# Attention over a dense adjacency matrix: TensorE's loop of eight pairs of passes written out as sixteen passes

## The chip, the cores and the metric

The kernel runs on one core of one Trainium2 chip. The metric is the device time of one execution in microseconds (us), the median of several runs. The core has five engines that run their own instruction streams and meet only at semaphores: TensorE (PE in the profile, with PEld for its weight loads), VectorE (DVE), ScalarE (ACT), GpSimd (POOL) and SyncE (SP), which here only issues DMAs. "xq" names such as SPq or PEq are the engines' sequencers.

## The reference

The program is one layer of a graph network with 3327 nodes and 256 features, and after it a product-key expert layer. What the change touches is the attention over the graph:

```python
h = (x @ W_w.T + W_b).reshape(Bn, H, D)                 # H = 8 heads of D = 32
s_src = jnp.einsum('bhd,d->bh', h, a_src)
s_dst = jnp.einsum('bhd,d->bh', h, a_dst)
e = jax.nn.leaky_relu(s_src[:, None, :] + s_dst[None, :, :], negative_slope=0.2)
e = jnp.where(adj[:, :, None] == 0, jnp.float32(-1000000000.0), e)
attn = jax.nn.softmax(e, axis=1)
h_prime = jnp.einsum('ijh,jhd->ihd', attn, h).reshape(Bn, H * D)
return jax.nn.elu(h_prime)
```

`adj` is 3327 x 3327, with about one percent of ones. After the attention come a residual addition, a layernorm, and the expert layer (queries, two top-16 selections of keys, their combination, a gated sum over experts), whose result is added again.

## The kernel before, in words

The program is a row of blocks, one after the other, with a barrier of all engines between two of them: `project` (the product with the weights), `adjacency` (the adjacency matrix is transposed to bytes in SBUF, `adjT`), `attention`, `residual` together with `router_weights`, and `experts`. The change is in TensorE's part of `attention` alone.

The nodes are padded to 26 tiles of 128. Because leaky_relu has two slopes, exp(e) of a pair (i, j) is one of two products of a factor of i and a factor of j, and a sign decides which. So `attention` needs no exponential of a 3327 x 3327 matrix: it needs, for each head, a mask (the sign of the sum, and the adjacency bit) times a matrix of prepared values.

A **pass** is one head and one half of the target nodes (13 tiles, `HT`): 8 heads x 2 halves = 16 passes (`PASSES`). Passes with an even number work on set 0 of the buffers and of the PSUM accumulators, passes with an odd number on set 1 (`s`). Each pass is cut into 13 **units** (`NU`) of two source tiles (`UNIT = 2`). For a unit:

- The sign mask is made by ScalarE (L591, two ACTIVATE Sign of 128 x 1664) for 8 of the 13 units, and by VectorE (L629, two TENSOR_SCALAR) for 5 of them (`by_act`). ScalarE's masks (`g_amask`) have 4 buffers, VectorE's (their storage lies in `xd`) have 2. A mask may be written once TensorE has freed the buffer's last unit (semaphore `g_free`).
- VectorE ANDs the mask with the adjacency bytes (L646 for ScalarE's masks, L649 for its own), and raises `g_ready`.
- TensorE waits for `g_ready` (the helper `hold`, L58 to L62) and runs 2 x 13 x 2 = 52 matmuls (L683), each with its own weight load: the mask's 128 x 128 tile is the weight, 66 columns of `xo` move. The last one raises `g_free`.

At the start of a pass TensorE also waits for that pass's loads (`g_in0` or `g_in1`, L674) and for the accumulators to be read out (`g_evac`, L676). VectorE reads the accumulators of pass p out and combines them in four parts (L610, L614, L619, L623) at units 1 to 4 of pass p + 1. SyncE issues the loads of pass p + 2 (L562 to L564: 832 KB, 858 KB and 13 KB) as soon as TensorE has freed the last unit of pass p.

Each engine walks through its work with a hardware loop (`Fori`) whose body is two passes, one for each set of buffers. TensorE's is L670 to L686: 8 rounds of 26 units, 1352 matmuls in a body. Semaphore targets inside a body depend on the round, so they are computed in a register.

Of the kernel before, what the change touches and what calls it, by code (L numbers as in the profile page):

```python
# [28 lines left out]
PASSES = 2 * H  # L29
# [28 lines left out]
def hold(eng, sem, value):  # L58


    eng.wait_ge(sem, value)
    eng.nop(nofuse=True)  # L62
# [461 lines left out]
def attention(nc, scratch_u, scratch_x, keep):  # L524


    with ExitStack() as ctx:
# [18 lines left out]
        loaded = [sem("g_in0"), sem("g_in1")]  # L546
        signs, made, ready, free, evac, step = (sem("g_signs"), sem("g_made"), sem("g_ready"), sem("g_free"), sem("g_evac"), sem("g_step"))


        NU = T // UNIT  # L550
# [7 lines left out]
        with nc.Block() as block:  # L558
            @block.sync
            def _(sp):  # L560
                def load(p, h, s):
                    sp.dma_start(ub[s], scratch_u[bass.ds(p, 1), :].partition_broadcast(P)).then_inc(loaded[s], 16)  # L562
                    sp.dma_start(xo[s].rearrange("p n t c -> p (n t c)"), scratch_x[bass.ds(h, 1)].rearrange("a p n t c -> p (a n t c)")).then_inc(loaded[s], 16)
                    sp.dma_start(nv[s][:], keep.negv[:, bass.ds(h, 1), :].rearrange("p a t -> p (a t)")).then_inc(loaded[s], 16)  # L564

                def turn(p, h, s):

                    sp.wait_ge(free, CREDIT + NU * (p - 1))
                    load(p, h, s)
                for s in range(2):  # L570
                    load(s, s, s)
                with sp.Fori(1, H // 2) as q:
                    for s in range(2):
                        turn(2 * q + s, 2 * q + s, s)
                with sp.Fori(0, H // 2) as q:
                    for s in range(2):
                        turn(H + 2 * q + s, 2 * q + s, s)
# [87 lines left out]
            @block.tensor  # L665
            def _(pe):
                t_ = nc.tensor
                pe.nop().then_inc(free, CREDIT)
                pe.nop().then_inc(evac, 4)
                with pe.Fori(0, PASSES // 2) as r:  # L670
                    for n in range(2 * NU):
                        s, j = n // NU, n % NU
                        if j == 0:
                            pe.wait_ge(loaded[s], 48 * (r + 1))  # L674

                            pe.wait_ge(evac, 2 * (2 * r + s) + 2)  # L676
                        hold(pe, ready, 2 * NU * r + n + 1)
                        for c in range(UNIT):
                            col = UNIT * j + c
                            for it in range(HT):  # L680
                                b, at = it // PER, it % PER
                                for part in range(2):
                                    last = t_.matmul(acc[s][:, b, at * XA:(at + 1) * XA], buf[n][:, c, it * P:(it + 1) * P],  # L683
                                                     xo[s][:, :, col, part * HA:(part + 1) * HA], start=(col == 0 and at == 0 and part == 0),
                                                     stop=(col == T - 1 and part == 1), skip_group_check=True)
                        last.then_inc(free, 1)  # L686
# [1069 lines left out]
```

## Time and profile before

| | us |
|---|---|
| median of 3 runs | 1840.61 (1836.89 to 1841.17) |
| the profiled execution, its own time | 1834.8 |
| its span on the core | 1833.1 |

Shares of the span in which an engine is busy: DVE 81%, PE 72%, PEld 59%, ACT 47%, POOL 25%. These are averages over stages with different limits. `attention` stands between about 335 and 783 us of the span: its first matmul starts at 347.28 us, and its last group of matmuls starts at 778.32 us and takes 1.76 us.

Busy time says how long instructions of an engine ran. The idle time before an instruction is put down to what ended it: another engine's instruction, a DMA, or "issue", which is time in which the engine waited for nothing that the profile shows. The timeline merges equal instructions in a row into one line; the number in brackets is the idle time ahead of that line.

### The profile page before, as it was taken

Reading aid. Unit: us, or ns where it says so; the run is one execution under the profiler, and the core shown is the slowest. Engines: PE = TensorE matmul, PEld = TensorE weight load, DVE = VectorE, ACT = ScalarE, POOL = GpSimd, SP = SyncE. Lnnn points to the kernel's source line nnn. Section 1 sums busy time; section 2 is a strip of 40 time slices with the busy share of each in tenths; the row PEclk is TensorE's granted clock in tenths of the full one; section 3 lists DMA queues with packets and bytes.
Section 4 is the critical chain, followed back from the end, with each engine's and each line's share of the span. In section 5 each row is a group of like instructions: output and inputs, shape, how many; then the busy total and the mean of one; then the engine's idle time right before and its main releaser. Section 6 shows DMA issues by size and latency. Waiting matters only on the chain.

```text
span 1833.1 us, 56022 instructions
## 1 busy us (share of the span) xinstructions
PE 1319.8 (72%) x20515; PEld 1078.3 (59%) x20515; DVE 1492.4 (81%) x6211; ACT 863.0 (47%) x1311; POOL 462.6 (25%) x834
## 2 busy tenths in 40 slices
PE   3849999678888778911687668669678669668635
PEld 2537777578887778910344447447457546546534
DVE  5764444489888889868589999999999999999973
ACT  1510000599998999813434254344344335335112
POOL 0222222000000000070025344345335335335330
PEclk9969999889888889965566787777778778779567
DMA  4146565122121222041000000000000000000000
GB/s 119 58 138 106 98 108 97 78 80 75 47 80 47 76 80 80 4 127 57 31 1 1 2 12 12 1 12 12 7 6 12 12 1 12 12 1 12 12 1 18
DMA packets 36455, 79.96 MB, mean 44 GB/s; under 512 B 7530, under 2 KB 26653, under 8 KB 36124
## 3 DMA queue, kind: packets, MB, share of 16 engines
q1 hardware_dynamic: 27688, 53.34, 8.3%
q0 software_dynamic: 3744, 22.14, 6.9%
q10 hardware_dynamic: 4820, 1.85, 0.4%
q8 instruction: 119, 1.95, 0.4%
q14 instruction: 84, 0.69, 0.1%
HBM read 85.29 MB, written 13.95 MB: 54 GB/s over the span
## 4 chain that ended last, share of the span: by engine, by line
DVE 25%; PE 11%; POOL 6%; issue 5%; ACT 3%; DVEq 0%; POOLq 0%; DMA 0%; ACTq 0%
DVE f_oa L1523 5%; PE f_psb L1296 3%; DVE f_idx L1467 3%; DVE f_zr L1456 2%; DVE f_idx L1462 2%; PE f_pss L1205 2%; DVE f_top L1460 2%; PE f_psb L1286 2%; DVE f_top L1452 2%; POOL f_ecand L1617 2%; POOL f_cand L1617 2%; DVE f_wob L1520 2%; DVE f_ob L1521 2%; DVE f_ob L1519 1%; ACT f_qT L1345 1%
## 5 line engine op out<-in xcount | busy, mean ns | idle before, releaser
L591 ACT ACTIVATE g_amask<-yT,g_nv 128x1664 fp8e4<-128x1664 f32 x256 | 403.7, 1669 | 37.6 <-PE g_acc L683 27.3
L683 PE MATMUL g_acc<-xd,g_amask 128*128 128x66 f16 x6656 | 240.9, 200 | 86.4 <-DVE g_amask L646 36.1
L683 PEld LDWEIGHTS g_acc<-xd,g_amask 128*128 128x128 fp8e4 x6656 | 230.3, 101 | 91.5 <-issue 91.5
L1286 PE MATMUL f_psb<-f_wob,f_oa 92*128 92x32 f16 x1664 | 92.5, 188 | 187.9 <-DVE f_oa L1523 177.0
L1286 PEld LDWEIGHTS f_psb<-f_wob,f_oa 92*128 92x128 f16 x1664 | 90.0, 104 | 191.7 <-DVE f_oa L1523 179.7
L629 DVE TENSOR_SCALAR xd<-yT,g_nv 128x1664 fp8e4<-128x1664 f32 x160 | 166.2, 1081 | 37.6 <-PE g_acc L683 37.6
L469 DVE TENSOR_SCALAR a_col<-a_pst 128x1024 uint8<-128x1024 bf16 x104 | 99.2, 1017 | 108.2 <-PE a_pst L498 108.2
L505 PE MATMUL a_psd<-xd,a_col 128*128 128x264 f16 x1352 | 159.2, 276 | 0.0
L646 DVE SCALAR_TENSOR_TENSOR g_amask<-g_amask,adjT 128x832 uint32<-128x832 uint32 x128 | 130.6, 1020 | 27.6 <-ACT g_amask L591 25.8
L683 PE MATMUL g_acc<-xd 128*128 128x66 f16 x4160 | 143.5, 195 | 0.0
L505 PEld LDWEIGHTS a_psd<-xd,a_col 128*128 128x128 fp8e4 x1352 | 127.9, 95 | 25.4
L683 PEld LDWEIGHTS g_acc<-xd 128*128 128x128 fp8e4 x4160 | 135.8, 99 | 0.0
L482 ACT ACTIVATE a_raw<-a_psd 128x264 f32<-128x264 f32 x52 | 17.5, 388 | 207.2 <-PE a_psd L505 207.2
L739 POOL TENSOR_SCALAR r_flag<-adjd 128x208 f32<-128x208 f32 x1 | 0.9, 935 | 450.1 <-POOLq L558 450.1
L1296 PE MATMUL f_psb<-upb,f_hh 128*128 128x256 f32 x416 | 114.0, 441 | 0.0
L1467 DVE FIND_INDEX8 f_idx<-f_top,f_zr 128x8 uint16<-128x128 f32 x416 | 111.3, 288 | 0.0
L1462 DVE FIND_INDEX8 f_idx<-f_top,f_z 128x8 uint16<-128x128 f32 x416 | 111.2, 288 | 0.0
L1456 DVE MATCH_REPLACE8 f_zr<-f_top,f_z 128x128 f32<-128x128 f32 x416 | 110.4, 278 | 0.1
L68 PE MATMUL f_psq<-yT,wqT 128*128 (+1 forms) x624 | 89.6, 287 | 29.0 <-ACT f_qq L1345 25.5
L1296 PEld LDWEIGHTS f_psb<-upb,f_hh 128*128 128x128 f32 x416 | 93.2, 228 | 15.9
L1376 ACT ACTIVATE f_res<-f_psb 128x256 f32<-128x256 f32 x26 | 10.0, 383 | 188.6 <-PE f_psb L1296 188.6
L1369 ACT ACTIVATE f_z<-f_psz 128x512 f32<-128x512 f32 x104 | 62.1, 597 | 74.3 <-PE f_psz L1231 74.3
(254 smaller groups left out, 3091.0 us busy)
## 6 DMA issues: line engine op xcount, KB each, us to landing
yT<-in_adj POOLq DMA_DIRECT2D x25, 831.8 KB, 7.2
xd<-scratch_x SPq DMA_DIRECT2D x16, 858.0 KB, 5.9
yT<-scratch_u SPq DMA_DIRECT2D x16, 832.0 KB, 4.5
scratch_x<-p_xb SPq DMA_DIRECT2D x8, 429.0 KB, 2.5
scratch_x<-xd SPq DMA_DIRECT2D x8, 429.0 KB, 2.6
f_x<-scratch_x SPq DMA_DIRECT2D x26, 128.0 KB, 2.4
out<-f_x SPq DMA_DIRECT2D x25, 128.0 KB, 1.7
p_xs<-in_x SPq DMA_DIRECT2D x3, 768.0 KB, 8.3
```

The lines of the kernel that those rows point to most:

```text
L469: v.tensor_scalar(col[s][:, g0:g0 + w, :].rearrange("p a b -> p (a b)"), ps_t[n][:, 0:w * P], 0.0, 64.0, ALU.not_equal, ALU.mult).then_inc ...
L505: last = t_.matmul(ps_d[s][k][:, 0:8 * HA], col[s][:, j, :].bitcast(FP8), xd[:, 4 * k:4 * k + 4, j, :], start=j == 0, stop=j == T - 1)
L591: ins = s_.activation(buf[n][:, c, :], ub[s], ACT.Sign, bias=nv[s][:, UNIT * j + c:UNIT * j + c + 1], scale=-1.0, saturate=False)
L629: ins = v.tensor_scalar(buf[n][:, c, :], ub[s], nv[s][:, UNIT * j + c:UNIT * j + c + 1], 2.0, ALU.is_gt, ALU.mult, saturate=False)
L646: v.scalar_tensor_tensor(bits, bits, 1, edges, ALU.logical_shift_right, ALU.bitwise_and).then_inc(ready, 1)
L683: last = t_.matmul(acc[s][:, b, at * XA:(at + 1) * XA], buf[n][:, c, it * P:(it + 1) * P], xo[s][:, :, col, part * HA:(part + 1) * HA], st ...
L1286: last = t_.matmul(bank[:].rearrange("p (b m g) -> p b m g", b=EB, g=QUAD)[:, :, m, :], oa[:, at // QUAD].rearrange("p a g -> p (a g)"), w ...
L1296: last = t_.matmul(ps_b[1 + t][:, 0:D], hh[:, t, b, :], k.up[:, b, :], start=b == 0, stop=b == EB - 1)
L1456: v.match_replace(zq(u, s, n), hi(u, n), zz(u, s, n), LOW).then_inc(S_["tstep"], 1)
L1462: last = v.max_index(idx[:, u, n, 0:8], hi(u, n), zz(u, s, n))
L1467: last = v.max_index(idx[:, u, n, 8:16], lo(u, n), zq(u, s, n))
L1523: last = v.tensor_scalar(oa[:, :, a, :], ea[:].rearrange("p (m g) -> p m g", g=QUAD), float(a), None, ALU.is_equal)
```

## The change

TensorE's loop over 8 rounds of two passes is written out: 16 passes in a row in the program, with no loop. Order, operands, buffers and semaphores of the matmuls stay as they are, and every semaphore target becomes a constant.

```diff
-                with pe.Fori(0, PASSES // 2) as r:
-                    for n in range(2 * NU):
-                        s, j = n // NU, n % NU
+                for p in range(PASSES):
+                    s = p % 2
+                    for j in range(NU):
+                        n = s * NU + j
                         if j == 0:
-                            pe.wait_ge(loaded[s], 48 * (r + 1))
-
-                            pe.wait_ge(evac, 2 * (2 * r + s) + 2)
-                        hold(pe, ready, 2 * NU * r + n + 1)
+                            pe.wait_ge(loaded[s], 48 * (p // 2 + 1))
+
+                            pe.wait_ge(evac, 2 * p + 2)
+                        hold(pe, ready, NU * p + j + 1)
                         for c in range(UNIT):
                             col = UNIT * j + c
                             for it in range(HT):
```

First place: TensorE, the entry into the attention and its first unit. `g_in0` and `g_in1` are the loads of the two sets, `g_evac` the read-out accumulators, `g_ready` the finished masks. Before:

```order
L665 UNCONDITIONAL_BRANCH [waits barrier_Pool_Activation_PE_DVE_SP_release]
L670 UNCONDITIONAL_BRANCH
L670 ISA
L676 ISA [waits g_in0]
L61 ISA [waits g_evac]
L683 MATMUL g_acc<-xd,g_amask 128x66 [waits g_ready]
L683 MATMUL g_acc<-xd,g_amask 128x66 x51
```

After:

```order
L665 UNCONDITIONAL_BRANCH [waits barrier_Pool_Activation_PE_DVE_SP_release]
L684 MATMUL g_acc<-xd,g_amask 128x66 [waits g_ready,g_in0,g_evac]
L684 MATMUL g_acc<-xd,g_amask 128x66 x51
L684 MATMUL g_acc<-xd,g_amask 128x66 [waits g_ready]
L684 MATMUL g_acc<-xd,g_amask 128x66 x51
```

The instructions that set up the loop and its registers are gone, and the three waits stand ahead of the first matmul with constants.

Second place: TensorE, the last unit of the second pass, where the loop's body ends, and what follows. Before, the branch goes back to the body's first unit seven times and then falls through to the block's end:

```order
L61 REGISTER_ALU
L683 MATMUL g_acc<-xd 128x66 [waits g_ready]
L683 MATMUL g_acc<-xd 128x66 x51
L670 REGISTER_ALU
L670 COMPARE_AND_BRANCH
L558 UNCONDITIONAL_BRANCH
```

After, the third pass stands there:

```order
L684 MATMUL g_acc<-xd 128x66 [waits g_ready]
L684 MATMUL g_acc<-xd 128x66 x51
L684 MATMUL g_acc<-xd,g_amask 128x66 [waits g_ready,g_in0,g_evac]
L684 MATMUL g_acc<-xd,g_amask 128x66 x51
L684 MATMUL g_acc<-xd,g_amask 128x66 [waits g_ready]
```

The branch is gone, and so is the REGISTER_ALU that stood ahead of each unit. The streams of the other four engines are the same, instruction by instruction.

## Rows read from the trace of the kernel before

**Rows 1.** The page: the span and the busy time of each engine

```profile
span 1833.1 us, 56022 instructions
...
PE 1319.8 (72%) x20515; PEld 1078.3 (59%) x20515; DVE 1492.4 (81%) x6211; ACT 863.0 (47%) x1311; POOL 462.6 (25%) x834
```

**Rows 2.** Waits between 335 and 783 us: engine, line, releaser; total, times, longest

```profile
DVE xd L629 <- PE g_acc L683: 37.6, 7, 6.3
...
ACT g_amask L591 <- PE g_acc L683: 27.3, 7, 5.2
```

**Rows 3.** Timeline of PE: start, length, line, work, idle time before it

```profile
450.90 1.76 PE L683 MATMUL g_acc<-xd 128*128 128x66 f16 x52
456.43 1.86 PE L683 MATMUL g_acc<-xd,g_amask 128*128 128x66 f16 x31 [3.76 <-DVE xd L614]
461.88 4.17 PE L683 MATMUL g_acc<-xd,g_amask 128*128 128x66 f16 x73 [3.58 <-issue]
...
470.75 1.78 PE L683 MATMUL g_acc<-xd 128*128 128x66 f16 x52
472.36 1.77 PE L683 MATMUL g_acc<-xd,g_amask 128*128 128x66 f16 x52
...
483.62 3.38 PE L683 MATMUL g_acc<-xd,g_amask 128*128 128x66 f16 x104
...
490.92 0.96 PE L683 MATMUL g_acc<-xd,g_amask 128*128 128x66 f16 x26 [0.69 <-DVE g_amask L646]
492.84 1.28 PE L683 MATMUL g_acc<-xd,g_amask 128*128 128x66 f16 x26 [0.96 <-issue]
```

**Rows 4.** Timeline of ACT, 320 to 800 us

```profile
342.77 63.03 ACT L591 ACTIVATE g_amask<-yT,g_nv 128x1664 fp8e4<-128x1664 f32 x40 [10.31 <-DMA g_nv<-negv]
408.60 50.45 ACT L591 ACTIVATE g_amask<-yT,g_nv 128x1664 fp8e4<-128x1664 f32 x32 [2.79 <-PE g_acc L683]
463.29 50.46 ACT L591 ACTIVATE g_amask<-yT,g_nv 128x1664 fp8e4<-128x1664 f32 x32 [4.24 <-PE g_acc L683]
...
735.79 37.93 ACT L591 ACTIVATE g_amask<-yT,g_nv 128x1664 fp8e4<-128x1664 f32 x24 [2.51 <-PE g_acc L683]
```

**Rows 5.** Timeline of DVE: two waits for TensorE, one round apart

```profile
413.14 2.08 DVE L629 TENSOR_SCALAR xd<-yT,g_nv 128x1664 fp8e4<-128x1664 f32 x2 [4.46 <-PE g_acc L683]
467.80 2.08 DVE L629 TENSOR_SCALAR xd<-yT,g_nv 128x1664 fp8e4<-128x1664 f32 x2 [5.87 <-PE g_acc L683]
```

**Rows 6.** DMA packets by queue from 465 to 484 us: packets, MB, share

```profile
q8 instruction: 5, 0.08, 1.9%
```

**Rows 7.** Timeline of SP: the loads' issue in the middle of a round

```profile
483.96 0.34 SPq L562 DMA_DIRECT2D yT<-scratch_u  x1
```

**Rows 8.** DMA from 484.6 to 490.4 us: no q8 row is among its queues

```profile
q1 hardware_dynamic: 422, 1.74, 86.3%
```

**Rows 9.** DMA from 490.4 to 490.7 us

```profile
q8 instruction: 1, 0.02, 20.0%
```

**Rows 10.** Windows: length, busy of each engine (instructions), PEclk, DMA share, GB/s

```profile
347.00:399.00 52.00, 44.62 (x1352) 43.67 (x1352) 48.89 (x55) 52.00 (x34) 0.00 (x0) 0.97 0.11 37
456.00:512.00 56.00, 46.55 (x1353) 46.16 (x1354) 50.12 (x61) 51.76 (x33) 0.00 (x0) 0.87 0.20 70
```

**Rows 11.** PE: attention's first and last groups, before the first jump, the last jump

```profile
347.28 2.92 PE L683 MATMUL g_acc<-xd,g_amask 128*128 128x66 f16 x52 [15.61 <-DVE g_amask L646]
...
396.85 1.76 PE L683 MATMUL g_acc<-xd 128*128 128x66 f16 x52
...
730.02 1.86 PE L683 MATMUL g_acc<-xd,g_amask 128*128 128x66 f16 x31 [3.61 <-DVE xd L614]
734.38 4.17 PE L683 MATMUL g_acc<-xd,g_amask 128*128 128x66 f16 x73 [2.50 <-issue]
...
778.32 1.76 PE L683 MATMUL g_acc<-xd 128*128 128x66 f16 x52
```

**Rows 12.** PE, the longest second stall

```profile
572.32 3.68 PE L683 MATMUL g_acc<-xd,g_amask 128*128 128x66 f16 x73 [4.97 <-issue]
```

## The prediction

> **What bounds the kernel now.** I began with the page [rows 1]: 1833.1 us of span, in an execution that took 1834.8 us. The shares say little, since the change touches one stage, the attention. There I asked first who waits for whom [rows 2]. ScalarE waits 7 times for TensorE, 27.3 us in all, and VectorE 7 times, 37.6 us in all. The loop runs 8 rounds, so it jumps back 7 times: the same count.
>
> The timeline of PE shows where [rows 3]. A round starts at 456.43 us, after 3.76 us of idle time. The profile puts that down to VectorE's L614, but 31 matmuls later TensorE stops again for 3.58 us with "issue" as the reason, in the middle of a unit whose mask was ready. No semaphore stands inside a unit, so this second stop can only be the engine's own: the next instructions weren't there. The first stop stands at the jump in every round. At the other boundary of two passes, in the middle of the round at 483.62 us, the same waits on loads and read-out accumulators stand and TensorE doesn't pause at all [rows 3]; and L676 asks only for the pass before last, whose L614 ran a pass earlier. So I take the first stop for the same thing as the second. All 7 jumps look alike; the last has 3.61 and 2.50 us [rows 11], and the longest second stop is 4.97 us [rows 12].
>
> ScalarE's timeline [rows 4] tells what this costs. It works in stretches of 32 ACTIVATEs, one round's number, and a stretch takes 50.46 us without a pause; between two stretches stands one wait for TensorE, 2.79, 4.24, ... 2.51 us. VectorE goes from 413.14 to 467.80 us [rows 5], 54.66 us a round, of which it waits 5.87, so its own work is 48.79 us. TensorE itself needs 26 units x 1.61 us (from one unit's start to the next, 470.75 to 472.36 [rows 3]) = 41.9 us. So a round takes 54.7 us now, and without the stops it would be ScalarE's 50.46, then VectorE's 48.79, then TensorE's 41.9.
>
> **The jump, and why it costs.** The body is 1352 matmuls, each a weight load and a matmul, so some 2700 instructions. Between 465 and 484 us, at TensorE's full speed, 5 packets of the instruction queue q8 pass, 0.08 MB [rows 6]: one of 16 KB for each 3.8 us, which at 31 ns for a matmul with its weight load (1.61 / 52) is about 125 matmuls. I call that a block; a round has 10.8 of them. So TensorE's code is being brought in all the time, in the loop as well; its body is not kept. A straight stream is brought in ahead of need and TensorE shows no stop in it (465 to 484 us: units every 1.61 us). At a jump the stream breaks: one wait for the target, and one for what follows it.
>
> The Trainium skill says this too (Runtime: NRT & Kernel Launch, section Instruction fetch mechanics): TensorE's instruction memory holds 2048 instructions, refilled in blocks of 256, and a taken branch to something outside it stalls for a fetch, whereas the crossing of a block boundary in straight code is mostly hidden. By that rule the change takes away the whole of the seven stalls and adds nothing. The trace agrees on the jump; on "hidden" it agrees only between loads, as the next part shows.
>
> **What the change removes.** Seven pairs of stops. TensorE's idle time is not what counts, but what of it reaches the engine that bounds the stage. ScalarE worked without a pause before the first jump, from 342.77 us on (63.03 us for 40 ACTIVATEs), though TensorE stood waiting at several places, and in every other round for 50.45 us. Its only losses are the 7 waits, 27.3 us. Without them it would finish 27.3 us earlier, and what follows its last mask (VectorE's AND, the last two units, the four combining steps, the barrier) is the same work. The other way round: from the first matmul at 347.28 to the end of the last group at 780.08 [rows 11] is 432.8 us. The first round lasts until 398.61 us, where the last unit ahead of the first jump ends [rows 11], or 51.3 us, and seven rounds of 50.46 us follow: 404.5 us, 28.3 less. The two agree within 1 us. The second is the ideal; I take the first, **-27.3 us**.
>
> The register instruction ahead of each unit goes as well (208 of them). It is hidden behind the wait for the mask: in a paced round TensorE waits for masks anyway, since it needs 41.9 of 50.46 us. I count it as nothing; were every one of them worth 0.05 us of TensorE's time, that is 1.3 us a round, still below the slack of 8.5 us. The setup at the entry is hidden too: TensorE waits 15.61 us there for its first mask [rows 11].
>
> TensorE's clock: in the first round, with no jump, the granted clock is 0.97, in a round with one 0.87 [rows 10]; of the two levels (1.2 and 2.4 GHz) that is more time at the lower one after the stops. So the change may also give back a little of TensorE's time. It bounds nothing here: nothing counted.
>
> **What the change adds.** TensorE's whole attention becomes one stream of 10,816 matmuls, some 86 blocks. The loop brings in its body each round as well, so there isn't more traffic. But each fetch must now keep up at places where it didn't matter before, and this is where I see a cost. SyncE issues a pass's loads at 483.96 us [rows 7]. From 484.6 to 490.4 us the data queue fills the DMA engines (86.3%), and no instruction packet starts [rows 8]; one starts at once when the load is done [rows 9]. TensorE stops at the end of a block 0.96 us for it and goes on at 492.84 us [rows 3], 8.9 us after the load's issue. A block lasts 50.46 / 10.8 = 4.7 us at ScalarE's pace, so a fetch that is wanted early in a load comes some 4 to 5 us late, one wanted at its end not at all.
>
> There are 14 such loads in the stage. What a late fetch costs, from both sides: nothing, as at the loads in the middle of a round (an issue stop of 0.96 us in the row shown, the longest of its six, and not one wait of ScalarE there); or as much as the worst second stop, 4.97 us [rows 12]. What ScalarE absorbs of a stop can be read off: at the jump of 456.43 us TensorE stood 3.76 + 3.58 = 7.34 us and ScalarE waited 4.24, so 3.1 us were absorbed; at that of 730.02 us it was 3.61 + 2.50 - 2.51 = 3.6 us. So the worst case costs 4.97 - 3.35 = 1.6 us a load, 14 x 1.6 = 22 us; the best case nothing, and not less, since the loads are as long as now. In the new stream the block boundaries fall at another place in each pass (676 matmuls are 5.4 blocks), so it is a mixture. With the lateness spread evenly from 0 to 4.97 us a third of the loads exceeds 3.35 us, by 0.8 us on average: 14 x 0.33 x 0.8 = 3.7 us. The rows in the middle of a round are nearer to it than this, since TensorE comes to a load with its masks full and not from another stop. I take **+2 us**, and keep 0 and 22.
>
> The Trainium skill has a rule on the same point (Trainium Kernel Development and Optimization, section Key Constraints): DMAs of all queues run on the same 16 engines and interleave. By interleaving an instruction packet would pass between data packets after a fraction of a microsecond, and the sum would be the full -27.3 us. The row shows no packet in 5.8 us; by it the sum is -25.3 us.
>
> **Sum.** -27.3 + 2 = -25.3 us: 1834.8 - 25.3 = 1809.5 us for the profiled execution. The runs' median, 1840.61 us, is 5.8 us above that execution, so for the median I say 1840.6 - 25.3 = **1815 us**. After the attention nothing else moves: the other streams are the same, and from 783 us on all begins behind the same barrier.
>
> **Rivals.**
> - *Late fetches eat much of the gain.* Loads delay a fetch in nearly every pass by 4 us or more, and since TensorE catches up only at the rate at which code arrives, one stop runs into the next. For it: the q8 packet waits for the whole load [rows 8, 9]. Against it: TensorE has 8.5 us of slack a round. Price 8 to 22 us: saving 5.5 to 19, time 1822 to 1835, middle 1827.
> - *VectorE or the stops' other cause takes over: no change.* If the idle time before 456.43 us really is VectorE's L614, as the page says, or VectorE turns out to need over 54 us in a round, only a few us go. Against: VectorE's work is 48.79 us, L614 was over before, and the second stop is named "issue". Time 1838.
> - *Slower: straight code arrives too slowly.* Its place is every block of the new stream, its price what a block takes to arrive above 4.7 us. The stage takes 432.8 us now for 86 blocks, so it becomes slower as soon as a block takes over 5.03 us on average. Between loads it takes 3.8 us [rows 6]. It comes to pass if the code is fetched only one block ahead, so that TensorE never makes up for a late one: 86 x 4.7 + 14 loads x 4 us = 460 us, +27 us, 1868. Against it: in the round shown TensorE made up for its stops, at 1.61 us a unit.
> - *Everything is hidden*, as by the rule on straight code. The full 27.3 or even 28.3 us: 1812 to 1813. It is at the near edge of my forecast, and I count it as part of it.
>
> **How the numbers follow.** Forecast (saving 20 to 29 us): 0.77, with its own range of 1811 to 1821. Late fetches: 0.13. No change: 0.05. Slower: 0.05. About 0.3% (5.5 us) is what a measurement can tell from no change. Faster by more than that: 0.77 and nearly all of 0.13, so 0.90; within it 0.05, slower 0.05. The range holds 8 in 10: below, the full saving and the runs' own spread of 4 us, 1810; above, into the late fetches, 1826.
>
> **What would show it.** In the changed kernel's profile there should be no idle pair of TensorE at the 7 old places, ScalarE should have hardly any wait for L683's successor (0 to 4 us in place of 27.3), VectorE's 37.6 us should shrink below 12 us and in part turn into waits for ScalarE, and the last matmul should end near 755 us. "Issue" stops of 1 to 4 us should remain 6 to 9 us after loads' issues. I am wrong if ScalarE still waits for TensorE by more than 10 us, or if the stage goes down and a later one up.

## The result

| us | before | sixteen passes written out |
|---|---|---|
| median, first comparison (4 runs each) | 1838.75 | 1808.70 (1804.37 to 1814.90) |
| median, second comparison (5 runs, 15 of before) | 1837.98 | 1806.85 (1805.11 to 1813.27) |
| the profiled execution, its own time / span | 1834.8 / 1833.1 | 1810.69 / 1808.7 |
| attention: ScalarE's first mask to GpSimd's first instruction of the next block | 440.5 | 411.5 |

The ratio to the kernel before is 0.9841 (95% interval 0.9804 to 0.9878), and in the second comparison 0.9833 (0.9807 to 0.9859): faster by some 30 us, or 1.6 to 1.7%. I had forecast 1815 us, with 1810 to 1826 as the range. The mechanism was the forecast one; the size was not, and the measured median lies 1.3 us below the range. One of the ten executions of `body_1092` below ran at a granted clock of 0.546 and took 2138.05 us; its ratio leaves that one out.

The page of the changed kernel, to be read beside [rows 1]:

```profile
span 1808.7 us, 55789 instructions
...
PE 1307.9 (72%) x20515; PEld 1065.8 (59%) x20515; DVE 1494.1 (83%) x6211; ACT 862.2 (48%) x1311; POOL 461.6 (26%) x834
```

Its waits from 335 to 760 us (engine and line, releaser; total, times, longest), beside [rows 2]:

```profile
PE g_acc L684 <- DVE g_amask L646: 61.7, 60, 15.4
DVE g_amask L646 <- ACT g_amask L591: 30.1, 15, 23.2
ACT g_amask L591 <- DMA g_nv<-negv: 10.0, 1, 10.0
PE g_acc L684 <- issue: 8.9, 6, 1.8
```

The rows "ACT g_amask <- PE" and "DVE xd L629 <- PE" of [rows 2] are gone. TensorE now waits for masks, VectorE for ScalarE's masks (23.2 of its 30.1 us are the wait for the first one), and ScalarE for nobody after its first loads. ScalarE's timeline, beside [rows 4], says the same in one line:

```profile
343.76 402.87 ACT L591 ACTIVATE g_amask<-yT,g_nv 128x1664 fp8e4<-128x1664 f32 x256 [10.04 <-DMA g_nv<-negv]
```

All 256 ACTIVATEs run without a pause. TensorE's timeline where the first jump stood (the round's last unit at 397.85, the next round's first at 399.45), where a late fetch shows, and at the end, beside [rows 3, 11]:

```profile
397.85 1.76 PE L684 MATMUL g_acc<-xd 128*128 128x66 f16 x52
399.45 1.77 PE L684 MATMUL g_acc<-xd,g_amask 128*128 128x66 f16 x52
401.79 1.77 PE L684 MATMUL g_acc<-xd,g_amask 128*128 128x66 f16 x52 [0.57 <-DVE g_amask L646]
...
408.37 1.98 PE L684 MATMUL g_acc<-xd,g_amask 128*128 128x66 f16 x59 [1.81 <-issue]
```

```profile
750.27 1.77 PE L684 MATMUL g_acc<-xd 128*128 128x66 f16 x52
```

At the place of the old pair of stops there is no idle time. One stop of 1.81 us stands inside a unit and ends 8.6 us after a load's issue at 399.80 us: the late fetch. The window of the stage (length, busy of each engine, PEclk, DMA share, GB/s):

```profile
347.00:753.00 406.00, 348.26 (x10816) 341.48 (x10816) 392.16 (x461) 399.63 (x255) 0.00 (x0) 0.99 0.18 64
```

TensorE's granted clock is 0.99 over the whole stage, where single rounds before had 0.87 to 0.97 [rows 10].

### The profile page after: what moved, and what is told of

The parts are those of the page before. It is cut to its first block, busy times and chain, and to the rows that moved or that the text cites. A ratio compares the mean times of both kernels' runs of the same rounds, so it can differ in the third digit from the quotient of the medians.

```text
span 1808.7 us, 55789 instructions
## 1 busy us (share of the span) xinstructions
PE 1307.9 (72%) x20515; PEld 1065.8 (59%) x20515; DVE 1494.1 (83%) x6211; ACT 862.2 (48%) x1311; POOL 461.6 (26%) x834
## 4 chain that ended last, share of the span: by engine, by line
DVE 23%; PE 12%; POOL 7%; issue 5%; ACT 4%; DVEq 0%; POOLq 0%; DMA 0%; ACTq 0%
DVE f_oa L1524 5%; PE f_psb L1297 4%; PE f_pss L1206 3%; DVE f_idx L1468 2%; POOL f_ecand L1618 2%; POOL f_cand L1618 2%; PE f_psb L1287 2%; DVE f_zr L1457 2%; DVE f_idx L1463 2%; DVE f_wob L1521 2%; DVE f_ob L1522 2%; DVE f_top L1461 2%; DVE f_top L1453 1%; ACT f_qT L1346 1%; DVE f_ob L1520 1%
## 5 line engine op out<-in xcount | busy, mean ns | idle before, releaser
L684 PE MATMUL g_acc<-xd,g_amask 128*128 128x66 f16 x6656 | 226.9, 195 | 70.8 <-DVE g_amask L646 61.7
L684 PEld LDWEIGHTS g_acc<-xd,g_amask 128*128 128x128 fp8e4 x6656 | 215.8, 98 | 77.8 <-issue 77.5
L629 DVE TENSOR_SCALAR xd<-yT,g_nv 128x1664 fp8e4<-128x1664 f32 x160 | 166.1, 1080 | 0.0
L646 DVE SCALAR_TENSOR_TENSOR g_amask<-g_amask,adjT 128x832 uint32<-128x832 uint32 x128 | 130.8, 1022 | 34.3 <-ACT g_amask L591 30.1
```

The costliest lines, as they stand in the source:

```text
L629: ins = v.tensor_scalar(buf[n][:, c, :], ub[s], nv[s][:, UNIT * j + c:UNIT * j + c + 1], 2.0, ALU.is_gt, ALU.mult, saturate=False)
L646: v.scalar_tensor_tensor(bits, bits, 1, edges, ALU.logical_shift_right, ALU.bitwise_and).then_inc(ready, 1)
```

## The experiments

All times are compared with runs of the kernel before on the same chip (medians from 1837.88 to 1840.95 us). "Attention" is measured as in the table above, in one profiled execution of each kernel: 440.5 us in the kernel before, 411.5 with the passes written out. It repeats far better than the whole time: the written-out passes took 411.46, 411.45 and 411.61 us in three profiles (the first measurement, `again` and `straight_again`).

| run | ratio to before, 95% | median us | attention us | ScalarE waits for TensorE, us |
|---|---|---|---|---|
| again | 0.9833 (0.9807 to 0.9859) | 1806.85 | 411.4 | 0 |
| straight_again | 0.9840 (0.9816 to 0.9864) | 1810.46 | 411.6 | 0 |
| one_round_loops | 0.9823 (0.9798 to 0.9848) | 1806.23 | 411.4 | 0 |
| four_pass_body | 0.9877 (0.9849 to 0.9905) | 1818.56 | 424.0 | 11.6 |
| half_loop | 0.9825 (0.9793 to 0.9858) | 1805.74 | 410.2 | 0 |
| half_straight | 0.9817 (0.9789 to 0.9846) | 1803.48 | 410.4 | 0 |
| body_1092 | 0.9979 (0.9964 to 0.9994) | 1834.79 | 440.0 | 26.4 |
| loads_later | 0.9966 (0.9948 to 0.9984) | 1832.67 | 439.7 | 10.0 |
| loads_off_the_jump | 0.9931 (0.9908 to 0.9954) | 1830.43 | 434.4 | 17.9 |
| more_traffic | 0.9852 (0.9825 to 0.9880) | 1811.00 | 411.4 | 0 |
| heavy_traffic | 1.0007 (0.9984 to 1.0029) | 1838.71 | 439.5 | 23.4 |
| balanced_84 | 0.9838 (0.9814 to 0.9862) | 1812.71 | 414.8 | 8.9 |
| balanced_86 | 0.9891 (0.9875 to 0.9908) | 1819.60 | 419.1 | 15.6 |
| walks_82 | 0.9800 (0.9773 to 0.9826) | 1801.96 | 406.2 | 0 |

### The changed kernel again

No edit (`again`, and `straight_again` beside the balanced kernels below).

> The sixteen written-out passes once more, beside fresh runs of the kernel before. Theory A (the gain is ScalarE's lost 27.3 us and nothing else; my late-fetch term of 2 us should have been 0): the attention again about 28 us shorter, ScalarE never waits for TensorE, time 27 to 29 us under the kernel before, ratio 0.984 to 0.9855. Theory B (late fetches do cost, and the first measurement was a lucky draw of the run-to-run spread): 23 to 26 us under it, ratio 0.986 to 0.9875.

> The sixteen written-out passes for comparison on the same chip: ratio to the kernel before 0.982 to 0.985, ScalarE without a wait for TensorE, attention 411.4 us from ScalarE's first ACTIVATE to the start of the next block.

Theory A holds for the stage: 411.4 and 411.6 us, ScalarE without a wait for TensorE in either. The ratios, 0.9833 and 0.9840, lean to theory A, the first even beyond its 0.984 to 0.9855. Alone they hardly exclude theory B: the intervals end at 0.9859 and 0.9864, and B began at 0.986. The stage decides.

### Is it the jump, or the registers?

```diff
-                with pe.Fori(0, PASSES // 2) as r:
+                for r0 in range(PASSES // 2):
+                    with pe.Fori(r0, r0 + 1) as r:
```

> Eight loops of one round each, in a row: every loop instruction and every register-computed target of the kernel before is kept, but nothing jumps back, since each loop runs once. Jump theory (the stops are TensorE waiting for code after a backward jump): same as the written-out passes, no pair of stops, ScalarE waits 0 us, about 28 us under the kernel before. Register theory (the registers, branches and the targets computed at run time cost the time): same as the kernel before, within 5 us.

The same stage as the written-out kernel, to 0.1 us. But this kernel keeps less than I expected of it. The pages of `one_round_loops`, of `four_pass_body` (next) and of the kernel pair further down, `half_loop` and `half_straight`, count these instructions:

```profile
span 1803.5 us, 55813 instructions
span 1822.9 us, 56014 instructions
span 1804.4 us, 45206 instructions
span 1801.1 us, 44973 instructions
```

The kernel before had 56022 [rows 1], the written-out one 55789. `one_round_loops` has only 24 more than the written-out one, three for each of its eight loops, so the 208 register instructions ahead of the units are not in it: with one round, the targets became constants. It shows that the entries and ends of loops cost nothing. The register theory has to be judged by the two kernels that keep the 208. `four_pass_body` has 8 instructions fewer than the kernel before and is 16.5 us faster in the attention; `half_loop` has 233 more than `half_straight`, just as the kernel before has 233 more than the written-out one, and the same attention (410.2 and 410.4 us). What cost was going back.

```diff
-                with pe.Fori(0, PASSES // 2) as r:
-                    for n in range(2 * NU):
+                with pe.Fori(0, PASSES // 4) as r:
+                    for m in range(4 * NU):
+                        n = m % (2 * NU)
...
-                        hold(pe, ready, 2 * NU * r + n + 1)
+                        hold(pe, ready, 4 * NU * r + m + 1)
```

> A loop of four rounds over a body of four passes: 3 jumps back in place of 7, with everything else as in the kernel before. Jump theory: 3 pairs of stops, ScalarE waits 3 x 3.9 = 12 us, about 16 us under the kernel before (4/7 of the gain). Register theory: same as the kernel before. If the length of the body alone were what hurts (more code, more fetches): slower than the kernel before.

Three pairs of stops, 11.6 us of ScalarE's waits (12 expected) and 16.5 us off the attention (16 expected; by the medians it is 19 us). A body twice as long is better, since it jumps less often. TensorE at the first of the three jumps:

```profile
448.72 1.76 PE L684 MATMUL g_acc<-xd 128*128 128x66 f16 x52
454.07 1.12 PE L684 MATMUL g_acc<-xd,g_amask 128*128 128x66 f16 x31 [3.58 <-DVE xd L649]
460.77 4.17 PE L684 MATMUL g_acc<-xd,g_amask 128*128 128x66 f16 x73 [5.59 <-issue]
```

The same 31 matmuls stand between the two stops, and the first stop is again put down to VectorE, but here to L649, where the kernel before had L614 [rows 3]. And at the first jump of the kernel before, the first stop has no name of another engine at all:

```profile
401.86 1.86 PE L683 MATMUL g_acc<-xd,g_amask 128*128 128x66 f16 x31 [3.25 <-issue]
```

The name changes with whatever VectorE was doing; the place is the jump's.

### Is it any jump, or a jump to code that is no longer there?

`half_loop` (a loop, as before) and `half_straight` (written out) leave out the second of each two matmuls; `body_1092` leaves it out in the last ten of the 26 units. The cut below shows the changed line alone; the flag `stop` of the last matmul moves along.

```diff
-                                for part in range(2):
+                                for part in range(1):                      # half_loop, half_straight
+                                for part in range(2 if n < 16 else 1):     # body_1092
```

> The loop of the kernel before with only the first of each two matmuls (the second half of the prepared values is left out): a body of 676 matmuls, some 1400 instructions. Jump theory in its full form (a jump stops TensorE because its target has to be brought in again, the body being longer than what TensorE holds): this body is held, so no instruction packets pass after the first round, no stops at the seven jumps, ScalarE waits 0 us, and the attention lasts as long as in the written-out kernel, 403 us of ScalarE plus a tail that is 1 to 2 us shorter. Rival (a jump back costs TensorE 3 us and more whatever its target): first stops of 3 us remain at the seven places; ScalarE, with TensorE's half load, absorbs most, but the stops are to be seen.

> The sixteen written-out passes with only the first of each two matmuls (the second half of the prepared values is left out). TensorE runs a unit in 0.8 us. Theory: bound by ScalarE as before, same time as half_loop within 3 us; some 43 instruction packets pass. Rival (straight code has a cost of its own that the full kernel hides): slower than half_loop by 5 us or more.

> The loop of the kernel before, where the last ten of the 26 units leave out each second matmul: a body of 1092 matmuls, some 2240 instructions. If what TensorE holds is 2048 instructions: the body does not fit, packets pass in every round, the seven pairs of stops stand as before, ScalarE waits 20 to 27 us. Rival (it holds more, and only the full body of 2760 is too long): no stops, ScalarE waits 0 us, like the written-out kernel.

This pair is the sharpest of the study. Instruction packets from 355 to 745 us, first of `half_loop`, then of `half_straight`, and from 345 to 750 us of `body_1092` (packets, MB, share):

```profile
q8 instruction: 5, 0.08, 0.1%
```

```profile
q8 instruction: 42, 0.69, 0.7%
```

```profile
q8 instruction: 81, 1.33, 1.4%
```

and `half_loop` at its first jump, the last two units of a round and the first two of the next:

```profile
393.77 0.97 PE L683 MATMUL g_acc<-xd,g_amask 128*128 128x66 f16 x26 [1.96 <-DVE g_amask L646]
394.71 0.96 PE L683 MATMUL g_acc<-xd 128*128 128x66 f16 x26
396.17 0.96 PE L683 MATMUL g_acc<-xd,g_amask 128*128 128x66 f16 x26 [0.50 <-DVE g_amask L646]
399.32 1.53 PE L683 MATMUL g_acc<-xd,g_amask 128*128 128x66 f16 x26 [2.18 <-DVE g_amask L646]
```

A loop of 676 matmuls brings in no code after its first round (the last of its five packets passes between 395 and 396 us), and the jump costs nothing that shows: the whole attention has no stop of TensorE with "issue" as its reason. With 1092 matmuls code comes in round after round and the stops are back at full size, although TensorE has less to do than in the kernel before:

```profile
447.78 1.62 PE L683 MATMUL g_acc<-xd 128*128 128x66 f16 x26
452.32 1.12 PE L683 MATMUL g_acc<-xd,g_amask 128*128 128x66 f16 x31 [2.92 <-issue]
458.06 4.18 PE L683 MATMUL g_acc<-xd,g_amask 128*128 128x66 f16 x73 [4.62 <-issue]
```

Here all seven first stops have "issue" as their reason. So the limit lies between 676 and 1092 matmuls with their weight loads (some 1400 and 2240 instructions). The Trainium skill (Runtime: NRT & Kernel Launch, section Instruction fetch mechanics) puts it at 2048 instructions; both runs agree with that, and none narrows it further.

### How much of the stops is the loads' doing?

```diff
-                    sp.wait_ge(free, CREDIT + NU * (p - 1))
+                    sp.wait_ge(free, CREDIT + NU * (p - 1) + 5)        # loads_later
+                    sp.wait_ge(free, CREDIT + NU * (p - 1) + 3 * s)    # loads_off_the_jump
```

The comments name the kernel that has the line.

> The loop of the kernel before, with each pass's loads issued five units later, so that they don't fall on the jump. Load theory (half of the stops at the jump is the data load that holds up the second block of code): the first stop stays 3.2 to 3.8 us, the second falls from 2.5 to 5.0 us to about 2, ScalarE's waits from 27.3 to about 14 us, 12 to 15 us under the kernel before. Pure jump theory (the loads play no part): stops and waits as before, same time within 3 us.

The first stops are 3.2 to 4.0 us and the second 0.6 to 1.7, near what the load theory says; the time is not (5 us under the kernel before by the medians, 12 to 15 expected): I had not reckoned that ScalarE, which works ahead of TensorE, would want the late loads. Its waits in this kernel, between 335 and 790 us:

```profile
ACT g_amask L591 <- DMA g_nv<-negv: 26.2, 7, 10.0
...
ACT g_amask L591 <- PE g_acc L683: 10.0, 9, 3.1
```

Of the 26.2 us 10.0 are the entry's, as always; 16.2 are new and stand in the place of the 17.3 us taken from TensorE's account. The attention stays at 439.7 us. The medians are 0.3% apart, which the attention does not show.

> The loop of the kernel before, where only the loads that fall on the jump are issued three units later. loads_later showed the second stops shrink but ScalarE waiting for its loads instead. Load theory: first stops 3.0 to 3.8 us, no second stop above 2.5 us, ScalarE waits for TensorE 8 to 14 us in all and for loads under 3 us, so 13 to 18 us under the kernel before. Rival (whatever a load no longer delays, something else does): within 5 us of the kernel before.

This time the loads came in time (1.1 us of new waits). One jump of it:

```profile
449.57 1.77 PE L683 MATMUL g_acc<-xd 128*128 128x66 f16 x52
454.54 1.86 PE L683 MATMUL g_acc<-xd,g_amask 128*128 128x66 f16 x31 [3.21 <-DVE xd L614]
457.51 3.90 PE L683 MATMUL g_acc<-xd,g_amask 128*128 128x66 f16 x73 [1.11 <-issue]
```

The first stop is unchanged, the second is 1.11 us in place of 3.58. ScalarE's waits for TensorE fall from 27.3 to 17.9 us (8 to 14 expected). The attention falls by 6.1 us and the median by 10.5, where I had expected 13 to 18: new stops of up to 2.4 us appear in the middle of units some microseconds later. So with the load out of the way of the second block a third of ScalarE's waits went (9.4 of 27.3 us), and a fifth of what the whole change gains in the attention. How much of the rest is the jump's own isn't shown, since the new stops are in it too.

### Can late fetches cost anything in straight code?

Behind each pass's loads one (`more_traffic`) or four (`heavy_traffic`) transfers of 858 KB go from memory to memory. The cut is `heavy_traffic`'s; the buffer `junk` and one wait for the copies at the stage's end are new too.

```diff
                     load(p, h, s)
+                    for c in range(4):
+                        sp.dma_start(junk[c, bass.ds(p, 1)], scratch_x[bass.ds(h, 1)]).then_inc(junked, 16)
```

> The sixteen written-out passes, with one more transfer of 858 KB from memory to memory behind each pass's loads. Queue theory (an instruction packet waits until the data ahead of it on the DMA engines is through): the window in which no packet starts grows from 6 to 9 us or more, stops in the middle of units grow from 2 to 3.6 us to 5 us and more, and ScalarE, which absorbs about 3.4 us, starts to wait: 10 to 40 us in all, time 10 to 40 us above the written-out kernel. Rival (TensorE's slack of 8.5 us a round absorbs any late packet): stops to be seen, ScalarE waits 0 us, same time.

The rival won: stops in the middle of units of up to 3.6 us, and no wait of ScalarE, attention 411.4 us.

> The sixteen written-out passes with four more transfers of 858 KB from memory to memory behind each pass's loads, so that the DMA engines are taken for some 15 us of each 25 us. If an instruction packet waits in proportion to the traffic ahead of it: stops in the middle of units of 6 us and more, ScalarE waits 20 us or more in all, attention over 425 us (411.4 without the traffic). If packets get through a filled queue after a bounded time (more_traffic, where packets passed 3.4 us before the burst's end): stops stay below 5 us, ScalarE waits under 8 us in all, attention 411 to 420 us.

Neither side was right. The stops stay short: the longest is 3.98 us before the matmuls at 624.51 us. But there are 27 of them. The waits of `heavy_traffic`:

```profile
PE g_acc L689 <- issue: 57.8, 27, 4.0
DVE xd L634 <- PE g_acc L689: 32.4, 24, 3.7
ACT g_amask L596 <- PE g_acc L689: 23.4, 17, 3.0
```

TensorE's 57.8 us of missing code use up its slack, ScalarE waits 17 times, and the attention is 28 us longer: the whole gain of the change is gone, at ratio 1.0007. So my rival "straight code arrives too slowly" is a real mechanism of this kernel. One transfer more did not bring it about, four did; where between them it begins was not measured. Over the stage the DMA engines are busy 18% of the time in the written-out kernel, 26% in `more_traffic` and 49% in `heavy_traffic`.

### Is ScalarE the bound now, and can its share be moved?

> Built on the written-out passes: ScalarE's and VectorE's walks written out too, VectorE makes 84 of the 208 sign masks in place of 80, and the last two combining steps of each pass go to GpSimd. ScalarE theory (the attention is now bound by ScalarE's 402.9 us): ScalarE has 248 ACTIVATEs, 248 x 1.577 = 391 us, VectorE 16 x 1.2 = 19 us less combining and 8 us more masks, so the attention shrinks by 10 to 12 us against the written-out kernel. Rival (VectorE, which in the written-out kernel waits for ScalarE only 30 us with 23 of them at the start, becomes the bound, or GpSimd slows it down): 0 to 5 us, or slower.

> The same with 86 masks for VectorE. ScalarE's work is 244 x 1.577 = 385 us, VectorE's about 383: if both ran without waiting, 16 to 18 us less than the written-out kernel; with some waiting between them I expect 12 to 15 us. Rival: VectorE bound, no better than balanced_84.

Of the edit the cut shows the number of masks and GpSimd's two steps; the written-out walks are left out of it.

```diff
+        UNITS, BY_DVE_ALL = PASSES * NU, 84
+        by_act = [not (u + 1) * BY_DVE_ALL // UNITS > u * BY_DVE_ALL // UNITS for u in range(UNITS)]
...
+            @block.gpsimd
...
+                    g_.tensor_tensor(comb[1], comb[1], bc(ch, HA), ALU.mult).then_inc(pooled, 1)
...
+                    g_.tensor_tensor(at, comb[0], comb[1], ALU.add).then_inc(pooled, 1)
```

Both missed: the attention grew to 414.8 and 419.1 us. In `balanced_84` ScalarE's own stretches came down to 391.3 us, as expected; but it waited 8.9 us for TensorE, and behind its last mask stood 14.6 us of other work in place of 8.6. VectorE, which makes or ANDs every mask, had become the engine that holds the stage. VectorE's timeline of `balanced_84`, away from GpSimd's work and beside it, and GpSimd's own:

```profile
440.32 2.08 DVE L620 TENSOR_SCALAR xd<-yT,g_nv 128x1664 fp8e4<-128x1664 f32 x2
442.31 1.02 DVE L635 SCALAR_TENSOR_TENSOR g_amask<-g_amask,adjT 128x832 uint32<-128x832 uint32 x1
...
454.43 2.73 DVE L620 TENSOR_SCALAR xd<-yT,g_nv 128x1664 fp8e4<-128x1664 f32 x2
457.08 1.76 DVE L635 SCALAR_TENSOR_TENSOR g_amask<-g_amask,adjT 128x832 uint32<-128x832 uint32 x1
```

```profile
454.66 1.61 POOL L651 TENSOR_TENSOR xd<-xd,c_all 128x429 f32<-128x429 f32 x1 [21.82 <-DVE xd L613]
456.42 1.53 POOL L655 TENSOR_TENSOR adjd<-xd 128x429 f32<-128x429 f32 x1
...
756.95 0.90 POOL L651 TENSOR_TENSOR xd<-xd,c_all 128x429 f32<-128x429 f32 x1 [19.87 <-DVE xd L613]
757.99 0.94 POOL L655 TENSOR_TENSOR adjd<-xd 128x429 f32<-128x429 f32 x1
```

While GpSimd runs its two steps, VectorE's pair of masks takes 2.73 us for 2.08, and the AND 1.76 for 1.02: 1.39 us lost in this pass, for the 1.2 us (two steps of 0.60) that it was spared. GpSimd is slowed as well: its last two steps, with VectorE idle, take 0.90 and 0.94 us. Over the stage 15 pairs of masks and 7 ANDs of VectorE are longer in this way, some 20 us in all (summed from its timeline), against 18 us spared in 15 passes; and four more masks cost it 4 x 2.08 = 8.3 us, with 6.9 us of waits to give away in the written-out kernel (30.1 - 23.2). The Trainium skill states such a sharing (GPSIMD Engine Reference, section 1. Specifications: GpSimd's interfaces to SBUF are shared with VectorE, with contention for instructions in a 2-port mode or with two SBUF inputs). The AND has two SBUF inputs and agrees; the mask reads one large tensor, and no trace says in which mode it runs. No run here gave GpSimd the work and left VectorE at 80 masks.

> Written-out passes, ScalarE's and VectorE's walks written out too, VectorE makes 82 of the 208 sign masks in place of 80, all four combining steps stay on VectorE. ScalarE theory: 252 ACTIVATEs x 1.577 = 397 us against VectorE's 392 + 4 us of work, so the attention goes from 411.4 to 406 to 409 us, and ScalarE waits for TensorE under 3 us: 3 to 5 us under the written-out kernel, which the trace of the stage shows and the medians hardly. VectorE theory (it is the bound already): attention 412 us or more, ScalarE waits 5 us or more.

The same written-out walks of ScalarE and VectorE, with 82 masks for VectorE and all four combining steps left on it. ScalarE's line:

```profile
341.12 396.58 ACT L590 ACTIVATE g_amask<-yT,g_nv 128x1664 fp8e4<-128x1664 f32 x252 [9.78 <-DMA g_nv<-negv]
```

252 ACTIVATEs in 396.58 us, 6.29 less for four fewer, and the attention is 406.2 us, 5.3 less: ScalarE holds the stage, and nothing of TensorE does. By its median, 1801.96 us, this is the fastest of all kernels run, 0.9800 (0.9773 to 0.9826). Against the written-out kernel that is 5 to 8.5 us by medians from different chips; the intervals of the two ratios overlap, and it is the stage that shows the gain.

## Why the prediction was wrong

**The mechanism, step by step, was right.** Shown: the pair of stops at each jump is missing code (`half_loop` against `body_1092` and `half_straight`, by the stops and by the packets). ScalarE as the engine through which the stops reach the time, and its 27.3 us, came as forecast; there is no idle pair at the old places, and the last matmul ends at 752.0 us (755 forecast). The naming of the first stop by the profile (VectorE's L614) was rightly set aside.

**The sum failed by its sizes**: +2 us for late fetches, where 0 was measured, -27.3 us for the stops, where -29.0 was measured, and 1840.61 us as the time to take them from.

**The term for late fetches**, "I take +2 us, and keep 0 and 22", measured 0: in the changed kernel, `again` and `straight_again` ScalarE never waits for TensorE, though stops of up to 3.3 us stand in the middle of units. One more transfer behind each load did not bring the term to life, four more did. I had spread the lateness evenly up to 4.97 us, which is a stop at a jump; in straight code the longest stop was 4.0 us even in `heavy_traffic`. And ScalarE absorbed more than the 3.35 us that I had read off at the jumps: a stop of 3.57 us before the matmuls at 411.36 us of `more_traffic` cost it nothing. The row "no packet in 5.8 us" [rows 8] was also read too strictly. In the changed kernel one packet starts in the middle of a load issued at 576.03 us, from 577.5 to 582.4 us:

```profile
q1 hardware_dynamic: 405, 1.63, 88.7%
q8 instruction: 1, 0.02, 1.2%
```

By the rule of the Trainium skill that I had set against this (Trainium Kernel Development and Optimization, section Key Constraints: DMAs issued from the SP, ACT and POOL queues share the 16 engines and interleave), the term would have been 0, as measured. The rule doesn't speak of instruction packets, and the rows lie between: packets are held up, only not always to the end.

**-27.3 us was too small by 1.7.** From ScalarE's first mask to the next block the stage went from 440.5 to 411.5 us, 29.0 less. The waits are 27.3 of it. ScalarE's busy stretches [rows 4] add up to 403.7 us before and 402.87 after: seven restarts cost 0.8 us. The tail behind its last mask went from 9.55 us (773.72 to 783.27) to 8.59 us (746.63 to 755.22), another 1.0. I had called the tail "the same work". The work is the same, but VectorE is closer behind: it starts on ScalarE's last mask 0.9 us after it is done (747.49 us), before 1.8 us (775.55 us). I also had the second estimate, -28.3, in hand. With the zero term this makes 3.7 us of the 6.6 between my sum, 1815.3 us, and 1808.7.

**The rest is the step from one execution to the median.** I took the median of the three runs shown, 1840.61 us. With a fourth run it is 1838.75, and over 15 runs 1837.98. That is 1.9 to 2.6 us. What is left is 1.0 us in the first comparison and 2.1 in the second (the difference of the medians, 30.05 and 31.13 us, less the stage's 29.04), within the spread of the runs. With both terms at their measured size the sum from 1840.61 would have been 1811.6 us, inside the range; the base and this rest put the median below it. The range's near edge, 1810, lies only 2 us below the full saving.

**The profiled execution hid the error.** I had said 1809.5 us for it and it took 1810.69. The attention was 3.7 us shorter than forecast, and the blocks after it 3.7 us longer (1808.7 - 755.22 = 1053.5, for 1833.1 - 783.27 = 1049.8), those before it 1.0 longer. "The stage goes down and a later one up" was one of my signs of being wrong. But in other profiles of straight passes what follows takes 1052.3 us (`again`) and 1050.2 (`one_round_loops`), in kernels with the loop 1051.5 (`loads_later`) and 1052.9 (`body_1092`). So it varies by a few microseconds in any kernel, and the medians fell by at least what the stage did.

**Of the rivals**, "no change" and the full size of "late fetches" did not come; "slower" didn't either, but `heavy_traffic` shows its place and price. "Everything is hidden" is what happened, though its 1812 to 1813 us are still 3 to 4 us above the median.

## What to carry to other kernels

A hardware loop is free as long as its body stays in the engine that runs it; here a body of 676 matmuls did and one of 1092 did not. In the kernel before, each jump back cost TensorE 6 to 8.5 us, of which 2.5 to 5.2, on average 3.9, reached ScalarE. Look for stops with "issue" as their reason at a fixed number of instructions behind a loop's start, and for instruction packets that go on round after round. Before giving work to an idle engine, look whether the engine it is meant to relieve gets slower beside it; and size a term by rows from its own situation, not by the worst row of another.

## What the runs showed of the hardware

Where the engine that holds a stage runs ahead of TensorE by a few buffers, single stops of TensorE don't reach it: ScalarE absorbed all of `more_traffic`'s 14, of up to 3.6 us, and lost 23.4 us when there were 27 of at most 4.0 us (`heavy_traffic`). A jump back to code that was no longer held showed as two stops, 31 matmuls apart, in each of the loops that were too long (the kernel before, `four_pass_body`, `body_1092`). GpSimd's TENSOR_TENSOR of 128 x 429 slowed VectorE's work beside it by 0.65 and 0.74 us, and itself from 0.90 to 1.61 us (`balanced_84`).
